# Sums of squares from three bfloat16 parts, and a third output tile moved, in a fused attention and expert kernel

## The diff under test

The float32 sum of squares `sqs[0]` is taken apart on VectorE, for heads 0 to 5: its upper 16 bits are a bfloat16 (`sq_top`, a view with a stride of two elements), and the rest is subtracted into `sqs[1]`, and the rest of that into `sqs[2]`. TensorE sums the three parts with bfloat16 products in one accumulation per tile: 15 products in place of five float32 ones. They stand behind `attend` in place of ahead of `project(s + 1, it, 3)`. The third output tile stands behind `values`. On VectorE the mean squares move behind `ax_lo`, the additions of tiles 0 and 1 behind `row_max`, and that of tile 2 behind `o_lo`. The new semaphores are `sq_rest` and `sq_parts`. GpSimd's `add_squares` writes `sqs[0]`; its place is unchanged.

```diff
-            sqs = sb("sqs", [P, 2, TOK], home=second)
+            sqs = [sb(f"sqs{i}", [P, 2, TOK], home=second) for i in range(3)]
...
+        sq_top = [a[:, :, :].bitcast(BF16).rearrange("p a (n w) -> p a n w", w=2)[:, :, :, 1] for a in sqs]
...
             def square_sums(hd, it):
-                pe.wait_ge(pool_sq, 2 * hd + 2 + 4 * it)
+                pe.wait_ge(sq_parts, 2 * hd + 2 + 4 * it)
                 if hd >= 1:
                     pe.wait_ge(dve_f, 5 * hd + 10 * it)
                 for t in range(TILES):
-                    l = sum_squares(hd, t, 7)
+                    for i in range(3):
+                        l = nc.tensor.matmul(ps[0:TROWS[t], 7, t:t + 1], sq_top[i][:, hd % 2, tcols(t)], onesb[:, 0:1],
+                                             start=i == 0, stop=i == 2)
                 l.then_inc(pe_stat, 1)
...
                 if 1 <= s <= UNITS:
                     attn_transpose(s, it)
-                if s % 2 == 1 and s >= 3:
-                    square_sums((s - 3) // 2, it)
                 if s + 1 < UNITS:
                     project(s + 1, it, 3)
                 if 1 <= s <= UNITS:
                     attend(s - 1, it)
+                if s % 2 == 1 and s >= 3:
+                    square_sums((s - 3) // 2, it)
...
                     if s % 2 == 1:
-                        output_tiles((s - 3) // 2, it, (0, 1, 2))
+                        output_tiles((s - 3) // 2, it, (0, 1))
                     else:
                         output_tiles((s - 4) // 2, it, (3, 4))
                 if 1 <= s <= UNITS:
                     values(s - 1, it)
+                if s % 2 == 1 and s >= 3:
+                    output_tiles((s - 3) // 2, it, (2,))
...
+            def square_rest(u, it):
+
+                p, c = (u // 2) % 2, slice(HALF * (u % 2), HALF * (u % 2) + HALF)
+                for i in range(2):
+                    if i == 0:
+                        dve.wait_ge(pool_sq, u + 1 + 4 * it)
+                    else:
+                        dve.wait_ge(sq_rest, u + 1 + 4 * it)
+                    V.tensor_tensor(sqs[i + 1][:, p, c], sqs[i][:, p, c], sq_top[i][:, p, c],
+                                    ALU.subtract).then_inc((sq_rest, sq_parts)[i], 1)
...
             def step(s, it=0):
+                odd = s % 2 == 1 and s >= 3
                 if 0 <= s < UNITS:
                     subtract_max(s, it)
-                if s % 2 == 1 and s >= 3:
+                if 2 <= s < UNITS - 2:
+                    square_rest(s - 2, it)
+                if 0 <= s < UNITS:
+                    row_sum(s, it)
+                    row_reciprocal(s, it)
+                    lambda_scale(s, it)
+                if 1 <= s <= UNITS:
+                    ax_lo(s - 1, it)
+                if odd:
                     hd = (s - 3) // 2
                     dve.wait_ge(pe_stat, hd + 1 + 2 * it)
                     if hd >= 1:
                         dve.wait_ge(pool_rinv, hd + 2 * it)
                     mean_squares(P, slice(0, 4), 7)
                     mean_squares(64, slice(4, 5), 7).then_inc(dve_stat, 1)
-                hd, tiles = ((s - 3) // 2, [0, 1]) if s % 2 == 1 else ((s - 4) // 2, [3, 4])
-                adding = s >= 3
-                if 0 <= s < UNITS:
-                    row_sum(s, it)
-                    row_reciprocal(s, it)
-                    lambda_scale(s, it)
-                if 1 <= s <= UNITS:
-                    ax_lo(s - 1, it)
-                if adding and s % 2 == 1:
-                    add_tiles(hd, it, tiles)
                 if s == 0:
                     weigh_first()
                 if s + 1 < UNITS:
                     row_max(s + 1, it)
-                if adding:
-                    add_tiles(hd, it, [2] if s % 2 == 1 else tiles)
+                if odd:
+                    add_tiles(hd, it, [0, 1])
+                elif s >= 4:
+                    add_tiles((s - 4) // 2, it, [3, 4])
                 if 1 <= s <= UNITS:
                     o_lo(s - 1, it)
+                if odd:
+                    add_tiles(hd, it, [2])
```

More of the change, by code:

```diff
@@ L248, in build @@
         dve_o = sem("dve_o")
+        sq_rest = sem("sq_rest")
+        sq_parts = sem("sq_parts")
         pool_sq = sem("pool_sq")
@@ L574, in sum_squares @@
             def sum_squares(hd, t, bank):
-                return nc.tensor.matmul(ps[0:TROWS[t], bank, t:t + 1], sqs[:, hd % 2, tcols(t)], ones[:, 0:1],
+                return nc.tensor.matmul(ps[0:TROWS[t], bank, t:t + 1], sqs[0][:, hd % 2, tcols(t)], ones[:, 0:1],
                                         start=True, stop=True)
             def square_sums(hd, it):
-                pe.wait_ge(pool_sq, 2 * hd + 2 + 4 * it)
+                pe.wait_ge(sq_parts, 2 * hd + 2 + 4 * it)
                 if hd >= 1:
@@ L1586, in _ @@
             dve.wait_ge(act_o, 2 * UNITS)
-            V.tensor_tensor(sqs[:, 1, HALF:TOK], sq[:, 0, :], sq[:, 1, :], ALU.add).then_inc(last_sq, 1)
+            V.tensor_tensor(sqs[0][:, 1, HALF:TOK], sq[:, 0, :], sq[:, 1, :], ALU.add).then_inc(last_sq, 1)
             dve.wait_ge(act_hi, 2 * UNITS)
@@ L1904, in add_squares @@
                 pool.wait_ge(act_o, 2 * u + 2 + 8 * it)
-                G.tensor_tensor(sqs[:, (u // 2) % 2, HALF * (u % 2):HALF * (u % 2) + HALF], sq[:, 0, :], sq[:, 1, :],
+                G.tensor_tensor(sqs[0][:, (u // 2) % 2, HALF * (u % 2):HALF * (u % 2) + HALF], sq[:, 0, :], sq[:, 1, :],
                                 ALU.add).then_inc(pool_sq, 1)
```

## The program it belongs to

```python
h = tokens(x)                                   # 16 images of 36 tokens, 256 wide: N = 576
h = layernorm(h + attention(h))                 # 8 heads
h = layernorm(h + ffn(h))                       # 8 experts, 2 per token, and a shared one

def attention(X):                               # per image and head
    attn = softmax(Q1 @ K1.T * s) - lam * softmax(Q2 @ K2.T * s)
    O = attn @ V                                # 36 x 256
    rms = sqrt(mean(O * O, axis=-1) + EPS)      # the sums of squares
    O = O / rms * rms_scale * (1 - LAMBDA_INIT)
    return concat_heads(O) @ Wo.T
```

## Where the time went without the edit

| | before |
|---|---|
| time, median of 3 runs | 317.59 us (317.37 to 318.51) |
| the profiled execution | 319.65 us, its span 317.7 us |
| TensorE busy | 300.1 us (94%) |
| VectorE busy | 220.7 us (69%) |
| ScalarE busy | 170.0 us (54%) |
| GpSimd busy | 151.1 us (48%) |

### Its profile

How to read it: one execution, slowest core, us unless ns; L and a number is a source line. 1 busy time by engine, 2 the same in 40 slices (tenths; PEclk the granted TensorE clock), 3 DMA queues, 4 the chain that set the end, 5 groups by cost and what they waited for, 6 DMA issues and landing times.

```text
span 317.7 us, 6503 instructions
## 1 busy us (share of the span) xinstructions
PE 300.1 (94%) x2249; PEld 287.4 (90%) x2249; DVE 220.7 (69%) x527; ACT 170.0 (54%) x380; POOL 151.1 (48%) x164
## 2 busy tenths in 40 slices
PE   7898999999999999999999998899978999999993
PEld 7788989999999999999999997789977999999972
DVE  2888587677577775777757968478749888886225
ACT  3753546645765457654575544436526788663300
POOL 2372336757856578565783555118600442223213
PEclk9999999999999999999999999679999999999999
DMA  7931599080340703405036000103421222221052
GB/s 237 304 124 51 144 280 341 3 262 14 105 170 0 273 1 97 176 0 206 1 117 264 2 1 2 50 2 127 140 69 34 66 68 82 69 68 36 33 164 77
DMA packets 17816, 33.85 MB, mean 107 GB/s; under 512 B 2780, under 2 KB 11548, under 8 KB 16764
## 3 DMA queue, kind: packets, MB, share of 16 engines
q1 hardware_dynamic: 16572, 30.21, 29.4%
q0 software_dynamic: 1216, 3.28, 3.0%
HBM read 26.91 MB, written 6.57 MB: 105 GB/s over the span
## 4 chain that ended last, share of the span: by engine, by line
PE 74%; DMA 8%; DVE 8%; SPq 2%; issue 2%; POOL 2%; ACT 2%; POOLq 0%; DVEq 0%; ACTq 0%
PE ps L422 17%; PE ps L424 15%; PE ps L423 15%; PE ps L858 7%; PE ps L553 6%; PE ps L524 4%; DMA qk_raw<-in_wqk 4%; PE ps L576 3%; DMA region<-in_x 2%; PE ps L847 2%; DMA ygot<-result_scratch 2%; POOL rstd L1864 1%; PE ps L769 1%; PE ps L811 1%; PE ps L538 1%
## 5 line engine op out<-in xcount | busy, mean ns | idle before, releaser
L1992 POOL DMA_INDIRECT result_scratch<-yrow,slot x16 | 18.9, 1184 | 54.7 <-DVE yrow L1795 51.6
L422 PE MATMUL ps<-hT,qks 128*128 128x288 f32 x128 | 39.4, 308 | 0.2 <-DVE oT L1448 0.2
L423 PE MATMUL ps<-hT,qks 128*128 128x288 f32 x128 | 37.7, 295 | 0.0
L424 PE MATMUL ps<-hT,qks 128*128 128x288 f32 x128 | 37.7, 294 | 0.0
L963 ACT ACTIVATE oT<-ps,cst 128x288 fp32r<-128x288 f32 x32 | 16.0, 501 | 39.1 <-PE ps L424 39.1
L963 ACT ACTIVATE qkT<-ps 128x288 f32<-128x288 f32 x64 | 26.0, 412 | 19.0 <-PE ps L424 19.0
L1905 POOL TENSOR_TENSOR sqs<-sq 128x288 f32<-128x288 f32 x15 | 12.2, 810 | 37.2 <-ACT sq L1035 37.2
L1744 DVE TENSOR_TENSOR weu<-we,weu 128x704 fp32r<-128x704 f32 x32 | 27.3, 887 | 0.6
L1897 POOL TENSOR_TENSOR prob<-prob,rsum 108x648 f32<-108x648 f32 x15 | 19.1, 1270 | 14.3 <-DVE rsum L1408 14.2
L422 PE MATMUL ps<-weu,xcol 128*128 128x352 f32 x64 | 24.9, 389 | 0.4 <-DVE xcol L1771 0.3
L422 PEld LDWEIGHTS ps<-hT,qks 128*128 128x128 f32 x128 | 24.0, 188 | 0.5 <-DVE oT L1448 0.4
(11 more groups left out here) (211 smaller groups left out, 944.3 us busy)
## 6 DMA issues: line engine op xcount, KB each, us to landing
we<-in_wexp SPq DMA_DIRECT2D x8, 1088.0 KB, 5.8
qk_raw<-in_wqk SPq DMA_DIRECT2D x8, 512.0 KB, 6.9
slot_scratch<-zero SPq DMA_DIRECT2D x1, 2064.0 KB, 10.5
xrow<-slot_scratch SPq DMA_DIRECT2D x16, 129.0 KB, 2.1
v_raw<-in_wv SPq DMA_DIRECT2D x8, 256.0 KB, 2.6
o_raw<-in_wo SPq DMA_DIRECT2D x8, 256.0 KB, 3.5
region<-in_x SPq DMA_DIRECT2D x4, 384.0 KB, 6.6
r<-in_w SPq DMA_DIRECT2D x5, 256.0 KB, 3.8
```

The lines of the kernel that those rows point to most:

```text
L422: nc.tensor.matmul(o, lhs[0], rhs[0], start=first, stop=False)
L423: nc.tensor.matmul(o, lhs[0], rhs[1], start=False, stop=False)
L424: return nc.tensor.matmul(o, lhs[1], rhs[0], start=False, stop=last)
L1992: G.indirect_dma_start(ys_dram, bass.IndirectOffsetOnAxis(slot[:, j:j + 1], 0), yrow[:, j % 3, :], None, bounds_check=2 * TOK + SLOTS - 1) ...
```

## Timing with the edit

The kernel now needs 1.3% less time.

The changed kernel took 312.19 us (median of 21 runs, 310.32 to 315.08); the kernel before, run beside it, took 317.37 us (21 runs, 313.70 to 321.73). The ratio, from which disturbed runs are left out, is 0.9873 with a 95% interval of 0.9838 to 0.9909: faster by 1.3%, or 0.0127 x 317.37 = 4.0 us (2.9 to 5.1 us). The profiled execution took 312.44 us, its span 310.6 us.

What follows compares the result with a forecast made beforehand. TensorE was taken to set the time where the change acts: 0.25 to 0.4 us per head from cheaper products plus 0.13 us from the tile's wait, together 0.4 to 0.5 us, times six 2.3 to 3.2 us; predicted 315.0 us, range 313.7 to 317.4 us.

Steps and rivals of the forecast that it cites:

- the price of a bfloat16 product: TensorE's sums of squares, odd steps: about 0.05 us per further product, 15 in 0.75 to 0.9 us, saving 0.25 to 0.4 us per head.
- The rival that the prediction feared: TensorE's sums: stride-two bfloat16 products cost 0.113 us each, 15 take 1.7 us, 0.57 us more per head; kernel near 320.2 us.
- The tile's wait: Third output tile on TensorE waits for VectorE to empty its bank; behind the values that goes, saving 0.13 us per head.
- Off the path: VectorE's two subtractions per unit, 0.46 us each, fit a 1.38 us wait, done near 122.8 us, sums wanted at 123.95 us.

## Looking back

### Why the prediction was right in direction and too small

- **The main cause.** The kernel became faster by 4.0 us (2.9 to 5.1) because 15 bfloat16 products of one column take half the time of five float32 ones: 0.56 us against 1.13 us per head. The time was measured on TensorE over the attention, from the attention transposes of unit 1 to the late ones of unit 14. With the sums and the third tile moved and the float32 products kept it was 123.43 us; with bfloat16 products in their place and all else equal it was 119.92 us: 3.51 us for six heads. The moves by themselves gave 124.54 - 123.43 = 1.11 us, and the subtractions took 120.96 - 119.92 = 1.04 us back. 3.51 + 1.11 - 1.04 = 3.58 us is the fall from 124.54 us before to 120.96 us after, within the measured interval.

- **The step that failed: the price of a bfloat16 product.** The prediction took 0.75 to 0.9 us for 15 of them, from a group of 14 products of the routing with 0.8 us of busy time, as (0.80 - 0.17) / 13 = 0.05 us each, and so a gain of 0.25 to 0.4 us per head. Measured are 0.56 us for 15, 0.037 us each, a gain of 0.57 us. This mis-sized term alone is 6 x 0.17 to 6 x 0.32 = 1.0 to 1.9 us. Two smaller errors go beside it: the subtractions, put at nothing, cost 1.04 us, and the moves brought 1.11 us where 6 x 0.13 = 0.78 us was forecast. Together the attention became 3.58 us shorter, where the forecast had 2.3 to 3.2 us.

- **Part of the distance to the forecast is not the attention's.** 3.58 us off the 317.59 us on record give 314.0 us, inside the forecast range of 313.7 to 317.4 us. The median that came, 312.19 us, is another 1.8 us lower. Behind the attention the code is the same, and its time varies from run to run, with the granted clock above all: one run of the changed kernel at a mean clock of 0.997 had a span of 308.5 us, one at 0.983 had 313.1 us. At an equal clock of 0.983 the two kernels are 4.25 us apart. So the mis-sized price explains that the gain in the attention was larger than forecast. The last 1.8 us lie outside it; whether the change has a share in them, no run here shows.

- **Why the routing's products were a poor source.** Their timeline before, and the window that ends among them (us, then busy us of the engines, TensorE's granted clock, DMA share and GB/s):

```profile
210.16 0.23 PE L779 MATMUL ps<-both,trib 128*128 128x8 bf16 x1
210.24 0.17 PE L779 MATMUL ps<-both,onesb 128*128 128x8 bf16 x1
210.27 0.17 PE L779 MATMUL ps<-both,trib 128*128 128x8 bf16 x1
210.30 0.20 PE L779 MATMUL ps<-both,onesb 128*128 128x8 bf16 x2
...
210.78 0.38 PE L779 MATMUL ps<-both,onesb 128*128 128x8 bf16 x5
211.09 0.40 PE L422 MATMUL ps<-h2T,w12s 128*128 128x288 f32 x1
```

```profile
200.32:210.50 10.18, 10.18 (x57) 9.46 (x58) 4.99 (x30) 3.52 (x6) 1.18 (x1) 0.52 0.15 39
```

  The granted clock was 0.52 there, close to the lower level (1.2 GHz), and 1.00 in the attention. The group's busy time is the time that its records cover, and products of another group (`trib`) start within it. Nor do the starts give one price: the first products follow each other by 0.03 us, but all 20 products of both groups take 211.09 - 210.16 = 0.93 us, 0.047 us each. Neither 0.03 us nor 0.05 us is the 0.037 us of products with one column, other weights and the full clock; which of these differences counts was not tried.

- **The rival that the prediction feared** (a bfloat16 product read with a stride of two elements costs as much as a float32 record, 0.113 us, and the kernel ends at 320.2 us) did not come: 0.037 us. The groups of weight loads, kernel after and kernel before (after the bar: busy us, mean ns of one, idle):

```profile
L589 PEld LDWEIGHTS ps<-onesb,sqs 128*128 128x128 bf16 x72 | 2.8, 101 | 0.0
```

```profile
L576 PEld LDWEIGHTS ps<-ones,sqs 128*128 128x128 f32 x48 | 5.8, 192 | 0.0
```

  A strided bfloat16 load of 128 columns has a record of 101 ns against 192 ns. The Trainium skill's page "TensorE: Matmul & The Clock Gate", section "Weight-path perf modes — Fast Weight Load (FWL) and DoubleRow", says that fast weight load is on when the number of weights is 128 and their type is not float32, and that it reads them "packed or strided". The two rows agree with a faster load of strided weights; whether this mode was on, no run here shows.

- **The tile's wait was sized about right, its role was not seen.** The forecast put 0.13 us per head on it; moving the tile and the sums together gave 0.18 us per odd step, and the two were not measured apart. But with the tile put back ahead of the values, under VectorE's new order, the kernel took 320.90 us, 1.0083 (1.0049 to 1.0118) of before: in each odd step tile 2 then waited 0.81 to 0.90 us for tile 0's addition. The move is what lets the mean squares and the additions come later.

- **"Off the path" held in the odd steps with little to spare, and failed in step 2.** The prediction took two subtractions of 0.46 us, about 1 us together, into a wait of 1.38 us on VectorE, done 1.1 us before the sums are wanted. The first of a pair did take 0.45 us, but the second took 1.42 us in odd steps and 2.5 us in even ones. In the odd step shown the pair is one line on VectorE:

```profile
120.12 1.91 DVE L1449 TENSOR_TENSOR sqs<-sqs 128x288 f32<-128x288 f32 x2
```

  It ends at 122.03 us and TensorE comes to the sums at 122.42 us: 0.39 us were left, and that they were enough was luck. In step 2, which the prediction did not look at, no output tile stands between the scores and the values, and TensorE waited 0.86 us. The even steps from 4 to 12 have output tiles there and pairs as long, and they kept their 8.86 to 8.93 us. Moving the pair later in step 2 brought a wait of 0.50 us in step 3 instead, and the attention stayed at 120.87 us.

### What to carry to other kernels

Price a short product by the distance of starts in the timeline over a whole series, in a stretch with the granted clock of the place where it will run, and not by the busy time of its group divided by its count. Where columns, weights or clock differ, carry the spread of such prices into the range. When work is moved onto an engine with idle time, look at the steps that differ from the steady one (here step 2, which lacks the output tiles), and at what the other engines run in that gap: here GpSimd's subtraction set when VectorE's second one ended. A change that frees the bottleneck may hang on an unimpressive move: try the parts apart before dropping one. And measure a gain in the stretch where it is made; the time of the whole kernel also carries the granted clock of every other stretch.

### What the runs showed of the hardware that was not expected

VectorE and GpSimd did not slow each other in proportion; one waited for the other's end. In an even step of the kernel after, the two subtractions of a pair and GpSimd's subtraction beside them, from the timelines of the two engines:

```profile
129.73 0.45 DVE L1449 TENSOR_TENSOR sqs<-sqs 128x288 f32<-128x288 f32 x1
...
130.22 2.52 DVE L1449 TENSOR_TENSOR sqs<-sqs 128x288 f32<-128x288 f32 x1
```

```profile
128.97 3.45 POOL L1877 TENSOR_TENSOR qks<-qk_raw,qks 128x1024 fp32r<-128x1024 f32 x1
```

The first subtraction, which follows VectorE's `prob` subtraction at once, takes 0.45 us; the second, of the same size, takes 2.52 us and ends at 132.74 us, 0.32 us after GpSimd's end at 132.42 us. It is so in all twelve pairs of the trace: the first takes 0.45 us, and the second ends 0.31 to 0.33 us after the GpSimd subtraction beside it. GpSimd's own grew too: the group of its 128x1024 subtractions in 50 to 160 us, kernel before and kernel after:

```profile
L1855 POOL TENSOR_TENSOR qks<-qk_raw,qks 128x1024 fp32r<-128x1024 f32 x6 | 17.8, 2971 | 0.0
```

```profile
L1877 POOL TENSOR_TENSOR qks<-qk_raw,qks 128x1024 fp32r<-128x1024 f32 x6 | 20.5, 3422 | 0.0
```

Of the 0.45 us, 0.09 us came with the moves alone (3.06 us in the mean); the subtractions add 0.35 us (3.42 us against 3.07 us without them), somewhat less than one subtraction of VectorE takes. VectorE's subtractions of the same width that read one operand from PSUM kept their time (0.45 us in the mean for `axT`, before and after). The Trainium skill's page "SBUF — State Buffer", section "Who interferes with whom", says that a VectorE instruction with two inputs in SBUF contends with a GpSimd instruction that reads SBUF, and that the port pair which the two engines share is an exclusive lock. These rows agree: 0.45 us for the one that got in, 2.52 us for the one that ended only after GpSimd. That this lock is the cause is the page's account; the rows show the times and the order.
